# An attention and expert block: half one's output on TensorE, the last products between the denominators, experts by tile

**Trace summary.** The page is one execution under the profiler, slowest core; times in us unless marked ns, Lnnn a source line. Parts: engine busy times, 40 slices in busy tenths (PEclk is TensorE's granted clock), DMA queues, the critical chain, the costliest instruction groups (busy, mean ns, idle before and its releaser), DMA issues.

```text
span 221.4 us, 3451 instructions; the slowest of 8 cores (220.5 to 222.0 us)
## 1 busy us (share of the span) xinstructions
PE 212.7 (96%) x1222; PEld 112.9 (51%) x1222; DVE 155.5 (70%) x352; ACT 101.2 (46%) x143; POOL 162.5 (73%) x91
## 2 busy tenths in 40 slices
PE   7999998999999999999999999999999999999992
PEld 3576565555455454555455544454554445447441
DVE  2787977685686577458656978585876497279994
ACT  2575576545653554456335435453453346422210
POOL 4145726699599979886989799889989999990022
PEclk9999999999999999999999999999999999999799
DMA  5730000000001001000100010001001000000002
GB/s 133 193 59 4 0 0 0 0 5 0 0 21 30 0 1 42 9 0 0 43 8 0 12 39 2 0 19 34 0 3 37 13 0 3 0 0 1 0 0 95
DMA packets 6800, 4.46 MB, mean 20 GB/s; under 512 B 2760, under 2 KB 6272, under 8 KB 6784
## 3 DMA queue, kind: packets, MB, share of 16 engines
q1 hardware_dynamic: 6064, 4.12, 7.1%
q10 hardware_dynamic: 720, 0.14, 0.4%
HBM read 2.13 MB, written 0.52 MB: 12 GB/s over the span
## 4 chain that ended last, share of the span: by engine, by line
PE 86%; DVE 9%; issue 2%; ACT 1%; POOL 1%; DVEq 0%; POOLq 0%; ACTq 0%
PE psum L1193 26%; PE psum L1174 20%; PE psum L1146 10%; PE psum L1183 6%; PE psum L1216 3%; PE psum L1282 3%; PE psum L1101 3%; PE psum L1108 2%; PE psum L1205 2%; PE psum L1102 1%; PE psum L1287 1%; DVE mx L820 1%; DVE rightb L793 1%; PE psum L1118 1%; DVE w_stage L872 1%
## 5 line engine op out<-in xcount | busy, mean ns | idle before, releaser
L469 POOL TENSOR_TENSOR prob_sum<-prob_sum,probs 128x1024 f32<-128x1024 f32 x46 | 109.9, 2389 | 18.9 <-ACT probs L571 14.9
L820 DVE TENSOR_REDUCE mx<-psum 128x2 f32<-128x1024 f32 x64 | 78.0, 1224 | 34.8 <-PE psum L1146 34.7
L571 ACT ACTIVATE probs<-psum 128x1024 f32<-128x1024 f32 x64 | 63.0, 1023 | 61.6 <-PE psum L1183 61.5
L1193 PE MATMUL psum<-probs,v 128*64 128x512 f32 x256 | 62.2, 605 | 0.0
L1193 PEld LDWEIGHTS psum<-probs,v 128*64 128x64 f32 x256 | 15.4, 136 | 30.6 <-issue 24.4
L1146 PE MATMUL psum<-k_hi,q_hi 64*128 64x512 f32 x128 | 28.8, 450 | 0.9 <-DVE mx L820 0.6
L1174 PE MATMUL psum<-q_hi,k_hi 64*128 64x512 f32 x128 | 25.9, 400 | 0.0
L1174 PE MATMUL psum<-q_lo,k_hi 64*128 64x512 f32 x128 | 25.3, 391 | 0.0
L1183 PE MATMUL psum<-m_rows,minus 64*128 64x512 f32 x128 | 25.2, 388 | 0.0
L1174 PE MATMUL psum<-q_hi,k_lo 64*128 64x512 f32 x128 | 25.2, 388 | 0.0
L1146 PEld LDWEIGHTS psum<-k_hi,q_hi 64*128 64x128 f32 x128 | 11.9, 183 | 17.9 <-issue 13.6
(11 more groups left out here) (222 smaller groups left out, 248.2 us busy)
## 6 DMA issues: line engine op xcount, KB each, us to landing
rden<-den_inv SPq DMA_DIRECT2D x48, 32.0 KB, 1.9
x_sb<-in_x SPq DMA_DIRECT2D x2, 256.0 KB, 3.9
wmod_sb<-in_wmod SPq DMA_DIRECT2D x1, 256.0 KB, 3.1
w_stage<-in_w_v SPq DMA_DIRECT2D x1, 256.0 KB, 3.5
wo_sb<-in_w_out SPq DMA_DIRECT2D x1, 256.0 KB, 3.7
out<-x2b SPq DMA_DIRECT2D x2, 128.0 KB, 1.8
out<-w_stage SPq DMA_DIRECT2D x2, 128.0 KB, 2.2
m_rows<-mT SPq DMA_DIRECT2D x14, 2.0 KB
```

The costliest lines, as they stand in the source:

```text
L469: G.tensor_tensor(total, so_far, probs[(n * JT + t) % RING][:], ALU.add).then_inc(summed, 1)
L571: A.activation(probs[j % RING][:], scores(j).rearrange("p k n -> p (k n)"), ACT.Exp, scale=SCALE).then_inc(exp_done, 1)
L820: V.tensor_reduce(mx2[:, i % 2, :, i // 2], rows_banks(r), AX, ALU.max).then_inc(rows_max, 1)
L1193: mm = T.matmul(ps_o[head * DH:(head + 1) * DH, :], v[:, t, h * DH:(h + 1) * DH], probs[j % RING][:, head * BANK:(head + 1) * BANK], start ...
```

**Old kernel.**

| what | us |
|---|---|
| median of 3 runs (224.24 to 224.79) | 224.67 |
| the profiled execution, its own time | 224.03 |
| its spans, over the cores | 220.5 to 222.0 |
| the page's core: span | 221.4 |
| TensorE busy | 212.7 (96%) |
| VectorE busy | 155.5 (70%) |
| ScalarE busy | 101.2 (46%) |
| GpSimd busy | 162.5 (73%) |

**Task.**

```python
h = _layernorm(x) * (1 + ca) + sa
x = x + ga * attention(h)          # 8 heads of 64, softmax over 1024 keys, W_out, layernorm, (y + x) / sqrt(2)
h = _layernorm(x) * (1 + cb) + sb
logits = h @ gate_w.T              # 8 experts
weights, idx = top_k(softmax(logits), 2)
base = h @ W_lin.T + b_lin
t = einsum('nd,nkdr->nkr', h, left[idx])
lora = sum(weights[..., None] * einsum('nkr,nkro->nko', t, right[idx]), axis=1)
out = x + gb * (base + lora)
```

**Change tried.** Half one's linear part is read right after its logits, ahead of the last sums. ScalarE scales it by the sum of the router's exponentials, TensorE adds it to the experts by a product with the identity in the same PSUM bank, ScalarE scales the total and it is stored at once; GpSimd's addition is gone. The last denominators are split by head, 64 equal columns instead of one for each tile, in banks 7 and 0, with the projections between the heads. VectorE takes the four parts of head one first, then head two's reciprocal, parts and moments. Half two's experts are four products of one tile each in four banks, and VectorE's output waits for each tile. Of the filling products, the five of 512 columns ahead of half two's turns become five of 384 columns, each released by a step of VectorE (two in the moments, three in the norm); the three later ones stay.

```diff
             def store_first():
                 for i in range(2):
+                    wait(sp, part_made, 2 + i * 2)
+                    sp.dma_start(out_tiles[:, i * 2:i * 2 + 2, :], ff[0].x2b[:, i * 2:i * 2 + 2, :]).then_inc(stored, 16)
...
-            pool.wait_ge(part_made, IT)
-            pool.wait_ge(tw_made, 2)
-            G.tensor_tensor(ff[0].x2b, ff[0].x2b, ff[0].yn, ALU.add).then_inc(early_made, 1)
...
+            def scale_rest():
+                wait(act, rsm_made, 1)
+                wait(act, fused_read, IT)
+                for t in range(IT):
+                    A.activation(ff[0].yn[:, t, :], ff[0].x2b[:, t, :], ACT.Identity, scale=ff[0].rsm[:, t:t + 1]).then_inc(rest_scaled, 1)
...
-                    A.activation(ff[0].yn[:, t, :], as_tiles(lora_bank(0, t // 2))[:, t % 2, :], ACT.Identity,
+                    A.activation(ff[0].x2b[:, t, :], as_tiles(lora_bank(0, t // 2))[:, t % 2, :], ACT.Identity,
                                  scale=ff[0].rrs[:, t:t + 1]).then_inc(part_made, 1)
...
             o_copy(LAST)
+            scale_rest()
             weighted_copy(0)
             output_part()
...
                     (inverse_std_psum if q == 0 else inverse_std)(norm, stage)
+                    if q == 1 and stage in (2, 4, 6):
+                        beats.append(own.n)
...
-            def output(i):
+            def output(t):
...
-                wait(dve, lora_mm, i + 3)
+                wait(dve, lora_mm, t + 3)
                 wait(dve, fused_read, (q + 1) * IT)
-                for k in range(2):
-                    t = i * 2 + k
-                    V.scalar_tensor_tensor(out=c.x2b[:, t, :], in0=as_tiles(lora_bank(q, i))[:, k, :], scalar=c.rrs[:, t:t + 1],
-                                           in1=c.x2b[:, t, :], op0=ALU.mult, op1=ALU.add).then_inc(out_made, 1)
+                V.scalar_tensor_tensor(out=c.x2b[:, t, :], in0=lora_tile(t), scalar=c.rrs[:, t:t + 1],
+                                       in1=c.x2b[:, t, :], op0=ALU.mult, op1=ALU.add).then_inc(out_made, 1)
...
                     logits(0)
+                    for k in range(IT):
+                        read_linear(0, k)
...
-            wait(dve, den_mm, LAST + 1)
-            own.did(V.reciprocal(late_rden[:], late_den))
-            own.settle()
+            def late_inverse(head):
+                wait(dve, den_mm, LAST + 1 + head)
+                own.did(V.reciprocal(late_rden[:, head * IT:(head + 1) * IT], late_den[head][:, :, 0]))
+                own.settle()
+            late_inverse(0)
+            for k in range(IT):
+                late_y(k, 0)
+            late_inverse(1)
             marks = []
-            for i in range(IT + 2):
+            for i in range(IT + 1):
                 if i < IT:
-                    late_y(i, 0)
-                    marks.append([own.n])
-                if 1 <= i <= IT:
-                    own.settle(marks[i - 1][0])
-                    late_y(i - 1, 1)
-                    marks[i - 1].append(own.n)
-                if i >= 2:
-                    own.settle(marks[i - 2][1])
-                    y_moments(1, i - 2)
+                    late_y(i, 1)
+                    marks.append(own.n)
+                if i == 1:
+                    beats.append(own.n)
+                if i >= 1:
+                    own.settle(marks[i - 1])
+                    y_moments(1, i - 1)
+            beats.append(own.n)
...
+            def late_denominators(head):
+                wait(pe, late_summed, JT - 1 - POOL_LAST + head)
+                if head == 1:
+                    wait(pe, fused_read, IT)
+                for k in range(IT):
+                    at = head * BANK + k * P
+                    mm = T.matmul(late_den[head][:, k, :], prob_sum[LAST % 2][:, at:at + P], ones[:], start=True, stop=True)
...
+            def first_experts():
+                for i in range(2):
+                    wait(pe, rest_scaled, 2 + i * 2)
+                    if i == 0:
+                        wait(pe, twT_made, 1)
+                    T.matmul(lora_bank(0, i), ident[:], pair_of(ff[0].yn, i), start=True, stop=False)
+                    T.matmul(lora_bank(0, i), ff[0].twT, pair_of(rightb, i), start=False, stop=True).then_inc(lora_mm, 1)
+            def second_experts():
+                wait(pe, twT_made, 2)
+                for t in range(IT):
+                    T.matmul(lora_tile(t), ff[1].twT, rightb[:, t, :], start=True, stop=True).then_inc(lora_mm, 1)
...
-            late_denominators()
+            late_denominators(0)
             late_project()
+            late_denominators(1)
             weighted_turn(0)
-            experts(0)
-            keep_warm(warm_bank, 5)
+            first_experts()
+            for beat in beats:
+                wait(pe, dve_own, beat)
+                T.matmul(warm_bank[:, 0:3 * P], ident[:], over_tiles(ident[:], 3), start=True, stop=True)
```

More of the change, by code:

```diff
@@ L106, in build_adaln @@
         y_late = [psum[:, 3, :], psum[:, 4, :]]
-        late_den = ps_misc[:, 0:2 * IT]
+        late_den = [psum[:, bank, 0:IT * DH].rearrange("p (t c) -> p t c", c=DH) for bank in (7, 0)]
         tw_bank = psum[:, 5, 0:P]
@@ L196, in lora_bank, with lora_tile @@
         def lora_bank(q, i):
-            return ps_o[:, i * 2 * P:(i + 1) * 2 * P] if q == 0 else psum[:, 2 - i, 0:2 * P]
+            return ps_o[:, i * 2 * P:(i + 1) * 2 * P]
+        def lora_tile(t):
+            return psum[:, (2, 1, 0, 7)[t], 0:D]
         def as_tiles(bank):
@@ L268, in build_adaln @@
             "y_rest_made", "shift_mm", "y_turned", "x2_made", "x2b_made", "xn2_made", "h2_turned", "h2_made", "fused_mm", "fused_read"))
-        logits_made, router_exp_made, tw_made, tw_turned, twT_made, lora_mm, center_mm, root_made, part_made, early_made, out_made, stored = (sem(n) for n in (
-            "logits_made", "router_exp_made", "tw_made", "tw_turned", "twT_made", "lora_mm", "center_mm", "root_made", "part_made", "early_made", "out_made", "stored"))
+        logits_made, router_exp_made, tw_made, tw_turned, twT_made, lora_mm, center_mm, root_made, rsm_made, rrs_made, rest_scaled, part_made, out_made, stored = (sem(n) for n in (
+            "logits_made", "router_exp_made", "tw_made", "tw_turned", "twT_made", "lora_mm", "center_mm", "root_made", "rsm_made", "rrs_made", "rest_scaled", "part_made", "out_made", "stored"))
         x_tiles = x.rearrange("(p t) d -> p t d", p=P)
@@ L335, in sums_before @@
             return (late_summed, t - POOL_LAST) if n == LAST and t > POOL_LAST else (summed, n * (JT - 1) + max(t, 1))
+        beats = []
         block = ctx.enter_context(nc.Block())
@@ L363, in maxima, with store_first, store_second @@
                                  mT[n % 2][head * IT:(head + 1) * IT, :].bitcast(F32)).then_inc(m_landed[n % 2], 16)
-            def store(q):
+            def store_first():
                 for i in range(2):
-                    wait(sp, *((early_made, 1) if q == 0 else (out_made, 2 + i * 2)))
-                    at = slice(q * IT + i * 2, q * IT + i * 2 + 2)
-                    sp.dma_start(out_tiles[:, at, :], ff[q].x2b[:, i * 2:i * 2 + 2, :]).then_inc(stored, 16)
+                    wait(sp, part_made, 2 + i * 2)
+                    sp.dma_start(out_tiles[:, i * 2:i * 2 + 2, :], ff[0].x2b[:, i * 2:i * 2 + 2, :]).then_inc(stored, 16)
+            def store_second():
+                for i in range(2):
+                    wait(sp, out_made, 2 + i * 2)
+                    at = slice(IT + i * 2, IT + i * 2 + 2)
+                    sp.dma_start(out_tiles[:, at, :], ff[1].x2b[:, i * 2:i * 2 + 2, :]).then_inc(stored, 16)
             def spread(n):
@@ L383, in _ @@
                 maxima(n)
-            for q in range(HALVES):
-                store(q)
+            store_first()
+            store_second()
             sp.wait_ge(stored, 16 * 2 * HALVES)
@@ L629, in _, with output_part @@
                         h2_copy(0, i)
-            def output_part():
-                wait(act, lora_mm, 2)
+            def scale_rest():
+                wait(act, rsm_made, 1)
                 wait(act, fused_read, IT)
                 for t in range(IT):
-                    A.activation(ff[0].yn[:, t, :], as_tiles(lora_bank(0, t // 2))[:, t % 2, :], ACT.Identity,
+                    A.activation(ff[0].yn[:, t, :], ff[0].x2b[:, t, :], ACT.Identity, scale=ff[0].rsm[:, t:t + 1]).then_inc(rest_scaled, 1)
+            def output_part():
+                wait(act, rrs_made, 1)
+                wait(act, lora_mm, 2)
+                for t in range(IT):
+                    A.activation(ff[0].x2b[:, t, :], as_tiles(lora_bank(0, t // 2))[:, t % 2, :], ACT.Identity,
                                  scale=ff[0].rrs[:, t:t + 1]).then_inc(part_made, 1)
@@ L866, in late_y @@
             def late_y(k, head):
-                y, i = ff[1].yn[:, k, :], 2 * k + head
+                y, i = ff[1].yn[:, k, :], head * IT + k
                 if head == 0 and k == 0:
```

(42 more changed lines are left out.)

**After the run.** Faster: a run takes 0.83% less time than it did.

The changed kernel takes 222.58 us (median of 4 runs, 222.37 to 223.17), beside 224.57 us for the kernel before (median of 4 runs). The ratio is 0.9917 with a 95% interval of 0.9893 to 0.9941: faster by 1.3 to 2.4 us.

The account below looks back on a forecast made before the run. One chain from VectorE to TensorE and back, from the last sums to half two's output, was taken as the bound; 0.1 us saved at the last head products and 0.25 us at the end gave 224.3 us, range 223.3 to 225.3.

Parts of the forecast that it names:

- the last head products: Ahead of these products, early linear reads save 0.7 us; split denominators and the dependent step eat 0.6 us; 0.1 us remains.
- the output by tile: At the very end, one output operation instead of two is left after half two's last expert product: about 0.25 us saved.
- the stores: The first store leaves the end, but the last store did not queue behind it, so this is worth nothing.
- the dependent reciprocal: Head two's reciprocal waits for denominators behind the projection, an extra VectorE step; part of the 0.6 us eaten.
- Pushed down the chain: Half one's linear reads move ahead of the late sums on VectorE; about 0.4 us of their 1.09 us delays the chain.
- The identity products and beats: TensorE's doubled products for half one's output, then five 384-column beats: half two's turns start about 0.7 us later, without cost.
- The way to the slower side: TensorE's clock at 0.50: doubled products and beats about 1.6 us later, router reads wait some 0.8 us, time 225.1 us.

**Why the prediction was wrong.**

The forecast was 224.3 us, 0.35 us below before, from 0.1 us at the last head products, 0.25 us from the output by tile and nothing from the stores. The time fell by 1.99 us in the medians, to 222.58 us, below the range given (223.3 to 225.3 us).

**The main cause** is the order at the last products. With one head's denominators ahead of the projection and the other's behind it, the first head part starts 2.23 us after the last weighing instead of 3.25 us. With the order alone put back, everything else as changed, it is 3.12 us, the stretch from the last weighing to the last output is 0.67 us longer, and the ratio to the kernel before goes from 0.992 to 0.995 (223.68 us). The second cause is that half one's stores left the end: with them held back the last landing is 0.45 us later and the time 223.36 us.

**The step that failed first** was the term for the last head products: of 0.7 us that the early reads save, 0.6 us was to be eaten by the dependent reciprocal and the new order of the head parts, and 0.1 us left. The new order gave back only 0.22 us (parts and moments 3.19 us instead of 2.97), and from the first exponential to half two's norm the changed kernel is 0.53 us shorter, where 0.1 us was forecast. What was saved was also not the idle time of VectorE alone: the projection itself ends 2.13 us behind the last weighing instead of 2.97, since 0.84 us of denominators moved behind it. The forecast credited the saving to the reads and counted the split as a cost only. But with the reads early and both heads' denominators ahead of the projection the first head part comes no sooner than in the kernel before (191.02 us behind the first exponential, and 190.93). Whether the split pays without the early reads was not tried.

**Pushed down the chain:** 0.4 us was to be lost to the late sums. The y addition did come 0.44 us later, and the last weighing, which stands behind its turn on TensorE, ended 0.27 us later; yet the last sum ended 0.11 us earlier. On the slowest cores the last two half sums took 1.76 us instead of 2.32 us: they began 1.53 us after the start of GpSimd's last residual addition, and 0.10 us after it in the kernel before. The longer sum ahead of them now begins inside an addition (at 197.29 us, in one of 196.36 to 197.63 us) instead of just ahead of one, and took 1.42 us instead of 1.21. The trace shows the overlap and the times; no run took GpSimd's work away. The Trainium skill ("SBUF — State Buffer", section "SBUF: two separate sides") says that among the engines only the port pair shared by VectorE and GpSimd is contended for. The rows go with it: the half sum that began 0.10 us after the addition took 1.72 us, the next one, behind the addition's end, 0.68 us.

**The output by tile** (four products and outputs of one tile each for half two) was sized rightly: 0.21 us against 0.25 forecast. But it does not stand by itself. Done alone it left the time where it was (0.9998), as the last store then waited behind the others at the queue (0.32 us behind its output instead of 0.11).

**The stores** were put at nothing, on the reading that in the kernel before the last store did not queue behind the first ones. That reading was wrong: the four issues there stood one behind another, and the last began some 0.04 us after the one ahead of it had ended and 0.12 us behind its output. With the output earlier the queue becomes the limit, and issues that follow each other are slower: 0.45 us instead of 0.33. In the whole change the last landing is 0.27 us nearer to the last output.

**The identity products and beats** (TensorE's added products for half one's output, then five filling products released by VectorE) were put at 0.7 us of delay to half two's turns, without cost. The turns came 3.33 us behind the norm, 0.5 us later than the 2.82 us of the kernel before at the full clock, and the router reads did not wait: without cost, as forecast.

**The way to the slower side**, TensorE at 0.50 with the doubled products, was real and did not happen: no core of the changed kernel showed 0.50 there. With denominators of one column again two of eight cores did, their turns came 1.4 to 1.7 us later, beside the 1.6 us given, and those cores were 0.5 to 0.7 us later at the end, beside the 0.8 us given. In four traced executions with 64 columns none of 32 cores fell, in four with one column 14 of 32. The forecast read the low stretch of another core of the kernel before as 204.4 to 207.7 us; on that core (5) it is 204.1 to 207.5 us.

**What was not seen at all** lies outside the instructions' rows: the last instruction fetch, a packet of 16 KB on queue 8. In the kernel before it fell between 204 us and after the end of the span; in the changed kernel it starts at 204.7 to 205.9 us on all eight cores, and the time beyond the longest span went from a median of 2.02 to 1.77 us. The kernel before with its five filling products cut into ten narrower ones showed the same on both counts (204.7 to 205.8 us, and 1.81 us). With 64 columns in the denominators as the only change the fetch came behind the end on all eight cores, and the time beyond was 2.22 us. In one traced execution of each the two go together; what sets the place of the fetch stays open.

So the steps that were shown sum to 1.0 us on the cores and 0.25 us beyond the span. The measured difference is 1.3 to 2.4 us, 1.99 us in the medians, so some 0.7 us of it stays open. The slowest of eight cores may be drawn from fewer disturbed ones (a fetch among the stores brought three of eight cores 1.5 us in one execution), but the spans leave little to that: the longest core stood 0.95 us above the middle one in 25 runs of the kernel before, and 0.67 us above it in the four runs of the changed kernel.

**What to carry to other kernels.**

When an engine waits for two things, ask which of them comes last after the change as well: here the early reads brought nothing without the new order of the products, and the output by tile nothing while the four stores stood together, as the next wait stands close behind. A saving that looks absorbed by a queue or a dependent step is to be followed to the last row of the new order, not of the old one. Before trusting a few tenths of a microsecond, compare stages from a point behind the loading of inputs, and look at the DMA view for instruction packets near the last stores.

**What the runs showed of the hardware.**

- Instructions are fetched during the run: queue 8 moved packets of 16 KB, 9 or 10 in an execution, each taking 0.9 to 1.6 us. The place of the last one moved when TensorE's instructions changed: with five wide products as ten narrow ones it came at 204.7 to 205.8 us on every core, with wider denominators alone behind the end on every core; with the kernel before it came anywhere from 204 us to after the end, or not at all. With such a packet among the stores a landing took 3.6 us, 1.5 us more than without.
- A store's issue took 0.33 to 0.38 us where the queue stood idle ahead of it, and 0.42 to 0.46 us where it followed another at once; one, issued while a packet of instructions was fetched, took 2.13 us.
- With one column moved in each of the last denominators, TensorE's granted clock fell to 0.50 (of its two levels, 1.2 GHz) behind them on four of eight cores, although TensorE counted as busy; with 64 columns on none. The products took about the same time either way (1.95 us and 2.00 us for both heads).
- A sum of 128x512 on VectorE took 0.68 us by itself and up to 1.7 us where GpSimd's addition had begun just before.
- On two cores of the runs TensorE's clock was low from about 11.5 to 15 us, and the first exponential started at 15.2 and 15.5 us instead of 12 to 14 us: a core's span can differ by 2 us for what happens at the start.
